# Second layer of a two-layer graph network: another order of hop chain, context, y and transposes

### What does this kernel compute?

```python
# graph part of layer 2, as the kernel computes it: edges counted into a dense 384x384 matrix `count`
g = x @ W1 + b1                                   # (384, 512)
for n in range(4):                                # hops, each needs the g of the one before
    a_i, a_j = g @ Wg[n, :512], g @ Wg[n, 512:]
    msg = tanh(a_i + a_j + bg[n]) * count         # (384, 384)
    g = g + msg.T @ g                             # sum over the edges that end in a node
# attention part of layer 2
q, k, v = x @ Wq + bq, x @ Wk + bk, x @ Wv + bv   # (384, 1024) each
q, k = softmax(q per head), softmax(k per head)
context = k.T @ v                                 # per head, 64x64
y = q + (q @ context) / (q . sum(k))              # per head
out = y @ Wp + bp
```

### Which lines change?

The hop chain's steps stand one to three units earlier in the list. The spread row of a hop takes the third bank of the next unit group instead of bank 6, and the last hop's sum takes that group's banks instead of 6 and 7. The product of message and `count` goes from GpSimd (POOL) to VectorE as a step of its own, `hop_mul`. Three output units of `wp` are cut: some of their tiles ("part" steps) are placed between context, y and transposes, the rest stays in the unit's own step. Two small row loads (`wg2`, `wg3`) are issued at other places.

```diff
-    after = {1: [("hop_dot", 0)], 3: [("hop_row", 0)], 4: [("hop_msg", 0), *exps("q", 0, 0)],
-             5: [*exps("q", 0, 1), *ends("q", 0, 0)], 6: [("hop_sum", 0), *exps("q", 0, 2), *ends("q", 0, 1)],
-             7: [*ends("q", 0, 2), ("hop_dot", 1)], 8: [*exps("k", 0, 0)],
-             9: [("hop_row", 1), *exps("k", 0, 1), *ends("k", 0, 0)],
-             10: [("queries", 0), ("hop_msg", 1), *exps("k", 0, 2), *ends("k", 0, 1)],
-             11: [("queries", 1), *ends("k", 0, 2), ("hop_sum", 1)], 13: [("hop_dot", 2)], 14: [("context", 0)],
-             15: [("hop_row", 2)], 16: [("hop_msg", 2), *exps("q", 1, 0), ("y", 0, 0)],
-             17: [*exps("q", 1, 1), *ends("q", 1, 0), ("y", 0, 2)],
-             18: [*exps("q", 1, 2), *ends("q", 1, 1), ("hop_sum", 2)], 19: [("transpose_y", 0), *ends("q", 1, 2)],
-             20: [*exps("k", 1, 0), ("transpose_y", 1), ("hop_dot", 3)], 21: [("queries", 2), *exps("k", 1, 1), *ends("k", 1, 0)],
-             22: [("hop_row", 3), *exps("k", 1, 2), *ends("k", 1, 1)], 23: [("queries", 3), *ends("k", 1, 2), ("hop_msg", 3)]}
+    after = {1: [("hop_dot", 0)], 3: [("hop_row", 0), ("hop_mul", 0)], 4: [("hop_msg", 0), *exps("q", 0, 0)],
+             5: [*exps("q", 0, 1), *ends("q", 0, 0)], 6: [("hop_sum", 0), *exps("q", 0, 2), *ends("q", 0, 1), ("hop_dot", 1)],
+             7: ends("q", 0, 2), 8: [("hop_row", 1), *exps("k", 0, 0), ("hop_mul", 1)],
+             9: [("hop_msg", 1), *exps("k", 0, 1), *ends("k", 0, 0)],
+             10: [("queries", 0), *exps("k", 0, 2), *ends("k", 0, 1)],
+             11: [("hop_sum", 1), ("queries", 1), *ends("k", 0, 2)], 12: [("hop_dot", 2)],
+             14: [("context", 0), ("hop_row", 2), ("hop_mul", 2)], 15: [("hop_msg", 2), ("y", 0, 0)],
+             16: [("y", 0, 2), *exps("q", 1, 0), ("hop_sum", 2)],
+             17: [*exps("q", 1, 1), *ends("q", 1, 0), ("transpose_y", 0), ("hop_dot", 3)],
+             18: [*exps("q", 1, 2), *ends("q", 1, 1)],
+             19: [("transpose_y", 1), *ends("q", 1, 2), ("hop_row", 3), ("hop_mul", 3)], 20: [("hop_msg", 3), *exps("k", 1, 0)],
+             21: [("queries", 2), *exps("k", 1, 1), *ends("k", 1, 0)], 22: [*exps("k", 1, 2), *ends("k", 1, 1), ("hop_sum", 3)],
+             23: [("queries", 3), *ends("k", 1, 2)]}
...
     run("wp", 0, 1)
+    steps.extend([("part", 0, 1, "wp", 4), ("context", 1)])
     run("wp", 4, 5)
-    steps.append(("context", 1))
+    steps.extend([("y", 1, 0), ("part", 0, 2, "wp", 1), ("y", 1, 2)])
     run("wp", 1, 2)
-    steps.append(("y", 1, 0))
+    steps.extend([("part", 0, 1, "wp", 5), ("transpose_y", 2), ("part", 1, 2, "wp", 5), ("transpose_y", 3)])
     run("wp", 5, 6)
-    steps.extend([("y", 1, 2), ("hop_sum", 3), ("transpose_y", 2), ("transpose_y", 3)])
     run("wp", 2, 4)
...
+IN_PARTS = {("wp", 4): 1, ("wp", 1): 2, ("wp", 5): 2}
...
         elif kind == "hop_row":
-            product(f"ai.{s[1]}", 6)
+            product(f"ai.{s[1]}", 3 * (group % 2) + 2)
         elif kind == "hop_sum":
             for t in range(NT):
 
-                product(f"hop.{s[1]}.{t}", 3 * (group % 2) + t if s[1] < HOPS - 1 else 6 + t % 2)
+                product(f"hop.{s[1]}.{t}", 3 * (group % 2) + t)
...
-                    if (name, i) == ("k", 4):
+                    if (name, i) == ("q", 5):
                         load_row("wg2", lambda: wait_emptied(sp, "k.0.2"))
...
-                    if (name, i) == ("v", 5):
+                    if (name, i) == ("k", 7):
                         load_row("wg3", lambda: sp.wait_ge(aij_ready, 3))
...
-                if s[0] == "hop_msg":
-
-                    wait_emptied(pool, f"ai.{s[1]}")
-                    pool.tensor_tensor(msg[:], msg[:], count[:], ALU.mult).then_inc(msg_f, 1)
...
+                if kind == "hop_mul":
+                    wait_emptied(dve, f"ai.{s[1]}")
+                    dve.tensor_tensor(msg[:], msg[:], count[:], ALU.mult).then_inc(msg_f, 1)
                 if kind == "hop_msg":
                     n = s[1]
-                    wait_emptied(dve, f"ai.{n}")
                     dve.wait_ge(msg_f, n + 1)
...
-                if kind == "unit":
-                    _, u, name, i = s
+                if kind in ("unit", "part"):
+                    name, i = s[-2:]
+                    u = UNIT_OF[(name, i)]
+                    tiles = range(IN_PARTS.get((name, i), 0), NT) if kind == "unit" else range(*s[1:3])
                     if by_tile(name, i):
                         continue
                     wait_split(pe, u)
...
-                        for t in range(NT):
+                        for t in tiles:
                             pr = f"{name}.{c}.{t}"
```

### What does the profiler show before the change?

How to read it: one execution, slowest core, us unless ns; L and a number is a source line. 1 busy time by engine, 2 the same in 40 slices (tenths; PEclk the granted TensorE clock), 3 DMA queues, 4 the chain that set the end, 5 groups by cost and what they waited for, 6 DMA issues and landing times. The chain is left out here.

```text
span 834.3 us, 11514 instructions
## 1 busy us (share of the span) xinstructions
PE 787.3 (94%) x4268; PEld 691.1 (83%) x4270; DVE 587.2 (70%) x1238; ACT 383.8 (46%) x798; POOL 61.9 (7%) x90
## 2 busy tenths in 40 slices
PE   5999999999999999998996799999998999999998
PEld 5888888899999899986883588788777878999886
DVE  8989879465546788886698767777786576766231
ACT  5312123363435676664577445574565123465220
POOL 2000000000000000001102212011001022000000
PEclk9999999999999999999999899999999999999999
DMA  5512133433333232169834357233223236334340
GB/s 198 182 58 74 51 125 103 133 119 103 102 127 118 95 89 95 45 229 300 238 131 99 101 149 202 94 120 124 83 77 120 73 104 152 102 133 146 126 139 38
DMA packets 28775, 102.17 MB, mean 122 GB/s; under 512 B 3736, under 2 KB 3864, under 8 KB 28464
## 3 DMA queue, kind: packets, MB, share of 16 engines
q1 hardware_dynamic: 24784, 86.76, 30.3%
q0 software_dynamic: 3936, 14.68, 8.2%
HBM read 91.99 MB, written 1.57 MB: 112 GB/s over the span
## 5 line engine op out<-in xcount | busy, mean ns | idle before, releaser
L1172 DVE TENSOR_TENSOR w_lo<-raw,w_hi 128x1024 fp32r<-128x1024 f32 x140 | 173.3, 1245 | 78.9 <-ACT w_hi L889 78.1
L889 ACT ACTIVATE w_hi<-raw 128x1024 fp32r<-128x1024 f32 x140 | 147.2, 1057 | 118.5 <-PE bank L1922 90.5
L1874 PE MATMUL bank<-xn1T,w_hi 128*128 128x384 f32 x448 | 115.2, 338 | 0.1
L1922 PE MATMUL bank<-w_hi,xn3T 128*128 128x512 f32 x288 | 94.9, 402 | 0.0
L1874 PEld LDWEIGHTS bank<-xn1T,w_hi 128*128 128x128 f32 x448 | 80.0, 188 | 1.2 <-issue 0.3
L1874 PE MATMUL bank<-xn1T,w_lo 128*128 128x384 f32 x224 | 75.0, 335 | 0.0
L1874 PE MATMUL bank<-xn4T,w_hi 128*128 128x384 f32 x256 | 65.2, 335 | 0.4 <-DVE xn4T L1163 0.4
L1922 PEld LDWEIGHTS bank<-w_hi,xn3T 128*128 128x128 f32 x288 | 55.6, 193 | 11.5
L1922 PE MATMUL bank<-w_lo,xn3T 128*128 128x512 f32 x144 | 57.2, 397 | 0.0
L1874 PEld LDWEIGHTS bank<-xn4T,w_hi 128*128 128x128 f32 x256 | 46.1, 188 | 0.6 <-DVE w_lo L1172 0.6
L1874 PE MATMUL bank<-xn4T,w_lo 128*128 128x384 f32 x128 | 42.8, 335 | 0.0
(11 more groups left out here) (352 smaller groups left out, 1697.7 us busy)
## 6 DMA issues: line engine op xcount, KB each, us to landing
raw<-weights SPq DMA_DIRECT2D x140, 512.0 KB, 3.3
row_sb<-rows SPq DMA_DIRECT2D x6, 512.0 KB, 5.8
kcat<-kcat POOLq DMA_DIRECT2D x16, 192.0 KB, 3.0
base<-rows POOLq DMA_DIRECT2D x6, 512.0 KB, 11.7
w2r<-w_in SPq DMA_DIRECT2D x1, 2048.0 KB, 8.8
w1r<-w_in POOLq DMA_DIRECT2D x1, 2048.0 KB, 8.6
x_sb<-x_in SPq DMA_DIRECT2D x3, 512.0 KB, 4.5
row_sb<-rows SPq DMA_DIRECT2D x6, 256.0 KB, 5.0
```

Of the source, the lines that this page charges most:

```text
L889: act.activation(w_hi[:, u % RING], raw[:, u % RAW], ACT.Copy).then_inc(hi_split, 1)
L1172: dve.tensor_tensor(w_lo[:, u % RING], raw[:, u % RAW], f(w_hi[:, u % RING]), ALU.subtract).then_inc(unit_split, 1)
L1874: last = pe.matmul(out_of(pr)[:, 0:N], w[pa][:, slot, k * P:(k + 1) * P], TT[src][:, pb, k], start=(k == 0 and m == 0), stop=(k == KD - 1 ...
L1922: last = pe.matmul(out_of(pr)[:], tile[:, pa, k, ts], w[pb][:, at_, j * HALF:(j + 1) * HALF], start=(kk == 0 and j == 0 and m == 0 and nam ...
```

### How fast was the old version?

| | before |
|---|---|
| median of 3 runs | 834.68 us (832.09 to 837.38) |
| profiled execution, its own time | 836.04 us |
| its span | 834.3 us |
| PE busy | 787.3 us (94%) |
| DVE busy | 587.2 us (70%) |
| ACT busy | 383.8 us (46%) |
| POOL busy | 61.9 us (7%) |

### What was expected?

The prediction took TensorE, busy for 94% of the span, to bound the kernel. Its sum was 834.7 - 6 (waits) - 2.5 (clock) + 1.5 (new waits) = 827.7 us, range 821 to 835 us.

### Faster or slower?

Faster: a run takes 1.5% less time than it did.

The changed kernel takes 821.36 us (median; 820.92 to 823.46) against 834.58 us before: a ratio of 0.9846, 95% interval 0.981 to 0.9882, or 13.2 us less. That is faster than the forecast 827.7 us and close to the lower end of its range, 821 to 835 us.

What follows compares the result with a forecast made beforehand.

Steps and rivals of the forecast that it cites:

- the ceiling: TensorE, 500 to 680 us: 9.0 us idle plus 5.4 us of lowered clock, about 14.4 us at most to win.
- 6 of 8.7 us of waits won: TensorE's six reachable waits, 2.5, 2.1, 1.4, 1.0, 0.9 and 0.8 us, sum to 8.7 us; 6 us counted as won.
- 1.5 us of new ones: New waits counted against the gain, 1.5 us; VectorE takes over four products of about 1.36 us, in order behind ScalarE's tanh.
- the listed waits: The six TensorE waits that the change can reach: 2.5, 2.1, 1.4, 1.0, 0.9 and 0.8 us.
- the feared end near 839 us: Opposite case: VectorE stalls on four products, splits and evacuates late; each stall costs TensorE 2 to 3 us, plus clock falls.
- the 2.1 and 0.8 us waits: Hop rows share bank 6 with query transposes; moving them to the unit groups' banks should remove these waits.
- the 2.5 us wait for the values' evacuation: First second-half wp tile waits for VectorE; said to shrink as TensorE arrives some 6 us later and one tile waits.
- 2.5 of the 5.4 us of lowered clock: TensorE's mean granted clock of 0.97 from 500 to 680 us costs 5.4 us; 2.5 us counted as won.
- the 7.0 us forecast: Whole-kernel gain: 6 us of waits and 2.5 us of clock won, less 1.5 us of new waits.

### Why the gain was larger than forecast

**The main cause.** TensorE bounds this kernel, and its pauses in the second layer's q, k, v and `wp` stage are gone: 9.0 us of waits before, none after, with the same matmuls. That pauses are what the time hangs on was tried directly: pauses put into the changed kernel (12.5 us in four places, no work added) brought it to 836.12 us, as slow as the kernel before (835.70 us beside it). What removed them is in the main the new order. With one other part of the change undone at a time, the kernel stayed near the 821.36 us of the whole change: 820.52 us with the product of message and `count` put back on GpSimd, 822.29 us with the hop rows put back in their old bank, 824.69 us with the `wp` units whole. Without the new order, neither of two parts won anything: the rows' new bank alone took 838.88 us against 835.89 us of the kernel before beside it, the cut of `wp` alone 835.22 us against 835.70 us. In the new order the small steps of VectorE and ScalarE stand so early that these engines are done when TensorE comes to the bank.

**What bounds the kernel, and the ceiling.** The prediction put TensorE first and took 14.4 us as the most that could be won: 9.0 us idle and 5.4 us of lowered clock between 500 and 680 us. TensorE as the bound held, and 13.2 us were measured. As a ceiling the sum is a little low: from the first q matmul to the last of `wp` the profiled kernel before took 195.3 us and the changed one 179.4 us, 15.9 us less. A gain of over 1% had been given a chance of 0.38, less than the 0.53 for a change within 1%.

**The step that failed: 6 of 8.7 us of waits won, and 1.5 us of new ones.** The prediction counted on 6 us of the listed waits being won and on 1.5 us of new ones coming, a balance of 4.5 us. These terms of the sum were mis-sized: all 9.0 us of waits went and no new ones came. Two discounts were not earned:

- The product of message and count on VectorE was expected to hold up what stands behind it. VectorE had room: it is busy for 146.89 of 180 us from 500 to 680 us after, and the feared end near 839 us, from late splits and softmax tiles, did not come. With the product alone put back on GpSimd the kernel took 820.52 us, the same. Which engine multiplies makes no difference that shows, since the hop sum stands far enough behind: the only wait that came with it was 0.3 us.
- The places around context, y and the transposes were expected to keep something. They do so if the pieces of `wp` are left whole: 824.69 us, with waits of 1.9 and 0.8 us. So the cut is worth 3.3 us, but only in the new order, where the last hop sum no longer fills the place: with the cut alone the kernel took 835.22 us, as before.

**Two reasons that did not carry the gain.** The prediction ascribed the end of the 2.1 and 0.8 us waits, which come from hop rows and query transposes in one bank, to the rows' new bank. The new bank does remove those two, but in the old order it brings a wait of 3.6 us for the keys' evacuation; and in the new order the two are gone even with the rows left in the old bank, at the price of waits of 1.3 and 0.9 us elsewhere. The prediction also held that the 2.5 us wait for the values' evacuation would go because a single tile of `wp` now stands in front of context, and because the last hop sum delays TensorE by some 6 us. With the cut alone that wait was 2.6 us, and context waited 1.3 us on top, so the single tile does not do it. The other reason fits the timelines: the hop sum ahead of the last values takes TensorE 6.28 us, VectorE has the last message behind it by then, and `vf` starts 0.8 us after the values end instead of 5.8 us. No run moved the hop sum alone.

**The clock.** The prediction counted on 2.5 of the 5.4 us of lowered clock. In the two profiled executions all of it came back, as the rows of the kernel before (clock third from the right) against the 1.00 of the changed one from 500 to 680 us show:

```profile
542.00:546.00 4.00, 4.00 (x13) 3.21 (x12) 1.24 (x3) 4.00 (x16) 2.54 (x1) 0.57 0.41 131
590.00:594.00 4.00, 4.00 (x15) 3.28 (x14) 3.83 (x8) 3.29 (x17) 0.00 (x0) 0.57 0.39 130
638.00:642.00 4.00, 3.92 (x10) 3.13 (x11) 4.00 (x7) 3.69 (x5) 0.00 (x0) 0.57 0.40 135
```

Each of these costs 0.43 x 4 = 1.7 us and follows a pause of 2.1, 1.4 and 2.5 us. But the pair of profiles overstates it. Averaged over runs the granted clock was 0.9899 before (19 runs, 0.984 to 0.994) and 0.9925 after (4 runs, 0.990 to 0.996): (1 - 0.9899) x 833.8 - (1 - 0.9925) x 820.1 = 8.4 - 6.2, about 2.3 us, a rough estimate with four runs on one side. So the clock's term was near the 2.5 us counted. Of the 6.2 us by which the gain was larger than the 7.0 us forecast, the pauses make 4.5 us.

**What the sum leaves.** 9.0 us of waits and 2.3 us of clock make 11.3 of the 13.2 us. Part of the rest seems to be that a wait costs more than its recorded length. With the hop rows put back in their old bank, in the new order, the clock stayed at 1.00 from 500 to 680 us, and two waits of 1.3 and 0.9 us made the stage 2.6 us longer (182.0 against 179.4 us), about 0.2 us more for each wait. For the seven waits that went, that would be some 1.4 us, an estimate. What is left lies within the spread of the runs (832.0 to 840.8 us before).

**What stays open.** That the order removed most of the waits is shown by undoing the other parts one by one; the order was not run by itself, and which of the moved steps won how much was not tried. Nor were the two row loads or the last hop sum's new banks undone. From 480 to 700 us of the trace before, neither TensorE nor VectorE is recorded as waiting for a load, and the wait between the last hop sum and the transposes in its banks is 0.9 us, so both can be small parts only, as far as these rows show.

### What carries over to other kernels?

Where one engine is busy for 94% of the span, list its waits and its lowered clock in the stretch that a reordering reaches: that is about the most that can be won, and a reordering that gives the other engines work ahead of need can win nearly all of it, as here 13.2 of 14.4 us. Here a new bank and a finer cut were worth nothing without the order: alone, one cost 3 us and the other won nothing that shows. Before moving a step to a bank, look at who held it last and how far back its evacuation lies.

### What did the runs show of the hardware?

The granted clock does not follow from the length of a pause alone. In the kernel before, TensorE's pauses of 2.1 and 1.4 us were followed by about 4 us at 0.57; the kernel with only the cut of `wp`, whose steps are the same up to there, has these two waits at the same lengths, and from 500 to 620 us its clock stayed at 1.00 (third number from the right):

```profile
500.00:560.00 60.00, 56.33 (x258) 46.13 (x257) 46.43 (x74) 37.80 (x128) 8.44 (x5) 1.00 0.45 133
560.00:620.00 60.00, 57.69 (x304) 48.74 (x304) 48.72 (x93) 32.18 (x114) 2.68 (x1) 1.00 0.30 102
```

With four pauses put into the changed kernel, the one of 5.6 us had a fall and the one of 3.0 us had none. At its low level the clock is 1.2 GHz of 2.4 GHz (0.50 in a whole stretch of 4 us, in the changed kernel with whole `wp` units). The Trainium skill, "TensorE: Matmul & The Clock Gate", Part 1: The HAM clock gate, says that the window in which the chip watches TensorE's activity is free-running and does not restart with the kernel, so that the place of a transition varies from run to run. The traces agree as far as they go: waits of 2.1 and 1.4 us stand with a clock of 0.57 behind them in one profile and with 1.00 in another, though of two kernels that differ further on. Between executions of one kernel, the one before, the mean granted clock went from 0.984 to 0.994 over 19 runs. A single profile is therefore a poor measure of what the clock costs; the mean over runs is better.
